# Mamba layer of a two-layer decoder: step sizes on 128 partitions, and the first loads of each block issued during the block before

## The diff under test

The setup block no longer waits for the input. `x_cols` comes in four pieces of 512 tokens with a semaphore each, and `x_rows` is issued in the next block. `mamba_dt` puts the four quarters of the tokens beside one another on 4 x 32 = 128 partitions, so each element-wise instruction covers 512 columns in place of 2048 and the scan takes two instructions in place of eight. The first buffers of the B/C weights, the head weights and the running sums become one set held over all four blocks (class `Ahead`), and their first contents are loaded one block early. The second head group's weights are also issued at the start of a heads block. The diff, cut:

```diff
@@ -83,16 +87,15 @@
 def setup_stage(nc, a, r):
 
     with ExitStack() as ctx, ExitStack() as ctx2:
-        loaded = ctx.enter_context(nc.semaphore("setup_loaded"))
         filled = ctx.enter_context(nc.semaphore("setup_filled"))
-        ctx.callback(lambda: clear(nc, (loaded, filled)))
+        ctx.callback(lambda: clear(nc, (filled,)))
         block = ctx2.enter_context(nc.Block())
 
         @block.sync
         def _(sp):
-            sp.dma_start(r.xT[:], a["xT"].rearrange("(k p) t -> p k t", p=P)).then_inc(loaded, 16)
-            sp.dma_start(r.x[:], a["x"].rearrange("(n p) e -> p n e", p=P)).then_inc(loaded, 16)
-            sp.wait_ge(loaded, 32)
+            for c in range(QUARTERS):
+                sp.dma_start(r.xT[:, :, c * QT:(c + 1) * QT],
+                             a["xT"].rearrange("(k p) t -> p k t", p=P)[:, :, c * QT:(c + 1) * QT]).then_inc(r.xT_loaded[c], 16)
 
         @block.gpsimd
         def _(pool):
...
-        mamba_dt(nc, a, r, cum_rows, dtc)
+        first = Ahead(nc, r, ctx)
+        mamba_dt(nc, a, r, cum_rows, dtc, first)
         for half in range(2):
-            mamba_bc(nc, a, r, half, cb)
-            mamba_heads(nc, a, r, half, cum_rows, dtc, cb)
...
+class Ahead:
+
+
+    def __init__(self, nc, r, ctx):
+        def sb(name, shape):
+            return ctx.enter_context(nc.sbuf_tensor(f"first_{name}", shape, F32))
+
+        def sem(name):
+            r.spent.append(ctx.enter_context(nc.semaphore(f"first_{name}")))
+            return r.spent[-1]
+
+        self.bc_w = sb("bc_w", [P, KE, 2, N])
+        self.bc_par = sb("bc_par", [P, 2, NPAR])
+        self.w_in = sb("w", [P, KE, HG, 2, HP])
+        self.w_out = sb("wo", [P, HG, E])
+        self.par = sb("par", [P, HG, NPAR])
+        self.dskip = sb("d", [P, HG])
+        self.cumb = sb("cumb", [P, HG, 2, S])
+        self.bc_loaded = sem("bc_loaded")
+        self.h_loaded = sem("h_loaded")
+        self.cums = sem("cums")
+
+    def load_bc(self, eng, a, half):
+        eng.dma_start(self.bc_w[:], a["w_bc"][half * GH]).then_inc(self.bc_loaded, 16)
+        eng.dma_start(self.bc_par[:], a["bc_par"][half * GH]).then_inc(self.bc_loaded, 16)
+
+    def load_heads(self, eng, a, half, cum_rows):
+        eng.dma_start(self.par[:], a["h_par"][half]).then_inc(self.h_loaded, 16)
+        eng.dma_start(self.dskip[:], a["d_skip"][half].partition_broadcast(P)).then_inc(self.h_loaded, 16)
+        eng.dma_start(self.w_in[:], a["w_xg"][half]).then_inc(self.h_loaded, 16)
+        eng.dma_start(self.w_out[:], a["w_out"][half]).then_inc(self.h_loaded, 16)
+        eng.dma_start(self.cumb[:].rearrange("p j u l -> p j (u l)"),
+                      cum_rows[half * HG:(half + 1) * HG, 0:2 * S].partition_broadcast(P)).then_inc(self.cums, 16)
+
+
+def mamba_dt(nc, a, r, cum_rows, dtc, ahead):
 
...
+        HB = QT // P
         wdt = sb("wdt", [P, KE, H])
-        hpar = sb("hpar", [H, 2])
-        aneg = sb("aneg", [H, 1])
-        raw = sb("dt_raw", [H, T])
...
+        hpar = sb("hpar", [P, 2])
+        aneg = sb("aneg", [P, 1])
+        raw = sb("dt_raw", [P, QT])
+        mag = sb("dt_mag", [P, QT])
+        dt = sb("dt_steps", [P, QT])
+        cum = sb("dt_cum", [P, QT])
+        ones = sb("dt_ones", [P, S])
+        ps = ctx.enter_context(nc.psum_tensor("ps_dt", [P, QT], F32))
+        pt = [ctx.enter_context(nc.psum_tensor(f"ps_dtt{i}", [P, HB, P], F32)) for i in range(2)]
...
         @block.sync
         def _(sp):
-            sp.dma_start(wdt[:], a["w_dt"].rearrange("(k p) h -> p k h", p=P)).then_inc(loaded, 16)
-            sp.dma_start(hpar[:], a["dt_par"]).then_inc(loaded, 16)
+            sp.dma_start(r.x[:], a["x"].rearrange("(n p) e -> p n e", p=P)).then_inc(r.x_loaded, 16)
+            ahead.load_bc(sp, a, 0)
             sp.wait_ge(summed, 1)
-            sp.dma_start(cum_rows, both[H:2 * H, :]).then_inc(stored, 16)
-            sp.wait_ge(stored, 16)
+            for c in range(QUARTERS):
+                sp.dma_start(cum_rows[:, c * QT:(c + 1) * QT], cum[c * H:(c + 1) * H, :]).then_inc(stored, 16)
+            sp.wait_ge(r.x_loaded, 16)
+            sp.wait_ge(stored, QUARTERS * 16)
 
         @block.tensor
         def _(pe):
             pe.wait_ge(loaded, 32)
-            for c in range(4):
+            for c in range(QUARTERS):
+                pe.wait_ge(r.xT_loaded[c], 16)
                 for k in range(KE):
-                    mm = pe.matmul(ps[c][0:H, :], wdt[:, k, :], r.xT[:, k, c * 512:(c + 1) * 512],
-                                   start=(k == 0), stop=(k == KE - 1))
+                    mm = pe.matmul(ps[c * H:(c + 1) * H, :], wdt[:, k, :], r.xT[:, k, c * QT:(c + 1) * QT],
+                                   start=(k == 0), stop=(k == KE - 1), tile_position=(0, c * H))
             mm.then_inc(prodq, 1)
-            pe.wait_ge(summed, 1)
-            for t in range(NT):
-                mm = pe.transpose(pt[t // 8][:, t % 8, :], both[:, t * P:(t + 1) * P],
-                                  r.ident[0:2 * H, 0:2 * H])
-            mm.then_inc(turned, 1)
+            for src, out, done in ((dt, pt[0], softp), (cum, pt[1], summed)):
+                pe.wait_ge(done, 2 if done is softp else 1)
+                for c in range(HB):
+                    mm = pe.transpose(out[:, c, :], src[:, c * P:(c + 1) * P], r.ident[:])
+                mm.then_inc(turned, 1)
 
         @block.scalar
         def _(act):
+            act.dma_start(wdt[:], a["w_dt"].rearrange("(k p) h -> p k h", p=P)).then_inc(loaded, 16)
+            act.dma_start(hpar[:], a["dt_par"]).then_inc(loaded, 16)
...
             dve.wait_ge(prodq, 1)
-            for c in range(4):
-                dve.tensor_scalar(raw[:, c * 512:(c + 1) * 512], ps[c][0:H, :], hpar[:, 0:1], None, ALU.add)
+            dve.tensor_scalar(raw[:], ps[:], hpar[:, 0:1], None, ALU.add)
             dve.drain()
             dve.scalar_tensor_tensor(out=mag[:], in0=raw[:], scalar=-1.0, in1=raw[:],
                                      op0=ALU.mult, op1=ALU.max).then_inc(biased, 1)
             dve.wait_ge(softp, 1)
-            dve.scalar_tensor_tensor(out=both[0:H, :], in0=raw[:], scalar=0.0, in1=mag[:],
-                                     op0=ALU.max, op1=ALU.add)
+            dve.scalar_tensor_tensor(out=dt[:], in0=raw[:], scalar=0.0, in1=mag[:],
+                                     op0=ALU.max, op1=ALU.add).then_inc(softp, 1)
             dve.wait_ge(acted, 1)
             dve.drain()
-            dve.tensor_scalar(raw[:], both[0:H, :], aneg[:, 0:1], -1.0, ALU.mult, ALU.mult)
+            dve.tensor_scalar(raw[:], dt[:], aneg[:, 0:1], -1.0, ALU.mult, ALU.mult)
             dve.drain()
-            for b in range(B):
-                sc = dve.tensor_tensor_scan(both[H:2 * H, b * S:(b + 1) * S], ones[:], raw[:, b * S:(b + 1) * S],
+            for b in range(QT // S):
+                sc = dve.tensor_tensor_scan(cum[:, b * S:(b + 1) * S], ones[:], raw[:, b * S:(b + 1) * S],
                                             0.0, ALU.mult, ALU.add)
             sc.then_inc(summed, 1)
-            dve.wait_ge(turned, 1)
-            for i in range(2):
-                dve.tensor_scalar(dtc[:, 8 * i:8 * i + 8, 0:H], pt[i][:, :, 0:H], 0.5, None, ALU.mult)
-                dve.tensor_copy(dtc[:, 8 * i:8 * i + 8, H:2 * H], pt[i][:, :, H:2 * H])
+            parts = dtc[:].rearrange("p (q c) h -> p q c h", q=QUARTERS)
+            for i, gain in enumerate((0.5, 1.0)):
+                dve.wait_ge(turned, i + 1)
+                for q in range(QUARTERS):
+                    dve.tensor_scalar(parts[:, q, :, i * H:(i + 1) * H], pt[i][:, :, q * H:(q + 1) * H], gain, None, ALU.mult)
 
...
-        w = [sb(f"bc_w{i}", [P, KE, BC, N]) for i in range(2)]
-        par = [sb(f"bc_par{i}", [P, BC, NPAR]) for i in range(2)]
+        w = [ahead.bc_w, sb("bc_w", [P, KE, BC, N])]
+        par = [ahead.bc_par, sb("bc_par", [P, BC, NPAR])]
...
-        loaded = [sem(f"bc_loaded{i}") for i in range(2)]
+        loaded = [ahead.bc_loaded, sem("bc_loaded")]
+        earlier = [half * (GH // 2) * 32, 0]
...
-            with sp.Fori(0, GH // 2) as g2:
-                for pg in range(2):
-
-                    sp.wait_ge(crossed, LEAD + (g2 * 2 + pg - 1) * (B // 2))
-                    sp.dma_start(w[pg][:], a["w_bc"][half * GH + g2 * 2 + pg]).then_inc(loaded[pg], 16)
-                    sp.dma_start(par[pg][:], a["bc_par"][half * GH + g2 * 2 + pg]).then_inc(loaded[pg], 16)
+            def load(g):
+                pg = g % 2
+                if g >= 2:
+                    sp.wait_ge(crossed, LEAD + (g - 1) * (B // 2))
+                sp.dma_start(w[pg][:], a["w_bc"][half * GH + g]).then_inc(loaded[pg], 16)
+                sp.dma_start(par[pg][:], a["bc_par"][half * GH + g]).then_inc(loaded[pg], 16)
+
+            load(1)
+            ahead.load_heads(sp, a, half, cum_rows)
+            for g in range(2, GH):
+                load(g)
...
```

(65 more changed lines are left out.)

## The computation

```python
# T = 8*256 tokens; H = 32 heads of P = 128, G = 8 groups with N = 128 states
gate, x_in, B_in, C_in, dt = split(x @ in_proj_w.T, ...)
xBC = silu(causal_conv4(concat(x_in, B_in, C_in)) + conv_b)      # per channel
dt  = softplus(dt + dt_bias)                                     # [T, 32], the step sizes
cum = cumsum(-exp(A_log) * dt, within each sequence)             # the running sums
L   = exp(cum[l] - cum[s]), l >= s                               # decay inside a sequence
y   = ((C B^T) * L) @ (dt * x_in) + D * x_in                     # per head
x   = layernorm(x + gated_rmsnorm(y, gate) @ out_proj_w.T)
```

## The kernel as it stood

| | us |
|---|---|
| median of three runs (3025.41 to 3030.62) | 3025.8 |
| the profiled execution | 3031.66 |
| its span in the profile | 3029.9 |
| TensorE matmul busy in the span | 2456.5 (81%) |
| VectorE busy | 1903.2 (63%) |
| ScalarE busy | 1594.1 (53%) |
| GpSimd busy | 933.8 (31%) |

### Profiler output for the unedited kernel

The page is one execution under the profiler, slowest core; times in us unless marked ns, Lnnn a source line. Parts: engine busy times, 40 slices in busy tenths (PEclk is TensorE's granted clock), DMA queues, the critical chain, the costliest instruction groups (busy, mean ns, idle before and its releaser), DMA issues. The chain is left out here.

```text
span 3029.9 us, 43289 instructions
## 1 busy us (share of the span) xinstructions
PE 2456.5 (81%) x12765; PEld 1546.8 (51%) x12767; DVE 1903.2 (63%) x4041; ACT 1594.1 (53%) x3562; POOL 933.8 (31%) x799
## 2 busy tenths in 40 slices
PE   4899999987999997577777955877768849699995
PEld 1456666654666665344444532333345514366663
DVE  4778888875888887788885136777444442233333
ACT  2577777755777773588894113655524410122232
POOL 0335544423545543000000021100021117455554
PEclk8899999998999998666656976999969969799997
DMA  2122122002121220740000000000010015588886
GB/s 67 36 69 42 55 58 43 15 15 63 50 63 43 55 37 28 255 146 1 1 1 34 0 19 1 1 1 1 1 25 1 1 59 175 161 196 188 196 201 153
DMA packets 127985, 193.69 MB, mean 64 GB/s; under 512 B 17697, under 2 KB 89121, under 8 KB 126497
## 3 DMA queue, kind: packets, MB, share of 16 engines
q1 hardware_dynamic: 84320, 135.37, 15.8%
q0 software_dynamic: 23616, 33.24, 5.8%
q10 hardware_dynamic: 19872, 22.90, 2.9%
HBM read 123.56 MB, written 67.91 MB: 63 GB/s over the span
## 5 line engine op out<-in xcount | busy, mean ns | idle before, releaser
L573 POOL TENSOR_TENSOR h_mix<-h_decay,cb 128x768 f32<-128x768 f32 x128 | 251.9, 1968 | 378.5 <-ACT h_decay L661 378.5
L238 DVE SCALAR_TENSOR_TENSOR h_pre<-h_px,h_par,h_pre 128x510 f32<-128x510 f32 (+2 forms) x384 | 286.5, 746 | 104.7 <-ACT h_pre L680 84.8
L2849 POOL DMA_INDIRECT moe_sums<-ex_y,ex_sidx x132 | 205.6, 1557 | 191.7 <-issue 74.8
L605 PE MATMUL h_px<-x_cols,h_w 128*128 128x512 f32 x512 | 244.3, 600 | 21.4 <-DMA h_d<-d_skip 21.4
L610 PE MATMUL h_pz<-x_cols,h_w 128*128 128x512 f32 x512 | 243.9, 599 | 8.9 <-DVE h_gate L719 8.8
L640 PE MATMUL h_po<-h_wo,h_h 128*128 128x256 f32 x1024 | 243.7, 382 | 4.1 <-issue 4.1
L692 ACT ACTIVATE h_xt<-h_pxt,h_sel 128x128 f32<-128x128 f32 x512 | 145.9, 367 | 148.4 <-PE h_pxt L629 148.4
L1242 ACT ACTIVATE xq_ex<-xq_ps,xq_nmax,xq_qs 128x512 f32<-128x512 f32 x256 | 205.4, 846 | 2.6 <-DVE xq_nmax L1298 2.5
L2912 PE MATMUL ex_pg<-ex_w,ex_xT 128*128 x528 | 189.6, 482 | 14.6 <-DVE ex_row L3034 10.9
L640 PEld LDWEIGHTS h_po<-h_wo,h_h 128*128 128x128 f32 x1024 | 185.8, 191 | 25.1 <-issue 4.7
L2969 ACT ACTIVATE ex_gate<-ex_pg 128x176 f32<-128x176 f32 x132 | 41.9, 317 | 257.9 <-DVE ex_row L3034 247.2
(11 more groups left out here) (400 smaller groups left out, 5621.1 us busy)
## 6 DMA issues: line engine op xcount, KB each, us to landing
h_cumb<-cum_rows SPq DMA_DIRECT2D x32, 1024.0 KB, 9.5
moe_tiles<-blank SPq DMA_DIRECT2D x4, 6804.0 KB, 45.4
ex_w<-moe_w SPq DMA_DIRECT2D x64, 352.0 KB
ex_xg<-moe_tiles ACTq DMA_DIRECT2D x138, 162.0 KB, 3.3
ex_wd<-moe_wd SPq DMA_DIRECT2D x64, 176.0 KB
h_w<-w_xg SPq DMA_DIRECT2D x8, 1024.0 KB, 11.7
h_wo<-w_out SPq DMA_DIRECT2D x8, 512.0 KB, 11.6
ex_back<-moe_sums SPq DMA_DIRECT2D x8, 512.0 KB, 7.7
```

Of the source, the lines that this page charges most:

```text
L238: ins = dve.scalar_tensor_tensor(out=out[:, :, back:S], in0=src[:, :, 0:S - back], scalar=par[:, at + CK - 1 - back:at + CK - back], in1=o ...
L573: pool.tensor_tensor(mix[j % 2][:], decay[j][:], cbj, ALU.mult).then_inc(matched, 1)
L605: mm = pe.matmul(px[j % 2][:].rearrange("p u l -> p (u l)"), w_in[s.pg][:, k, j, 0, :], r.xT[:, k, s.p * 2 * S:(s.p + 1) * 2 * S], start=( ...
L2849: pool.indirect_dma_start(out=r.sums[i % 2][:, :], out_offset=bass.IndirectOffsetOnAxis(ap=sidx[i][:, 0:1], axis=0), in_=y[i][:], in_offse ...
```

## Timing with the edit

Faster: a run takes 1.3% less time than it did.

The changed kernel takes 2987.46 us in the median (four runs, 2980.28 to 2993.95), the kernel before 3026.14 (3025.41 to 3030.62). The ratio is 0.9869 with a 95% interval of 0.9841 to 0.9896, a gain of about 39 us that may be 31 to 48. The time lies inside the predicted range and 2 us above the predicted figure.

What follows compares the result with a forecast made beforehand. Loads and a narrow chain were taken to set the start of TensorE's work, with no engine full there. Savings of 24 + 16 = 40 us were to turn 3025.8 into 2985.5 us, range 2976 to 2997.

Steps and rivals of the forecast that it cites:

- The start would be worth 24 us, the first B/C matmul at about 30: Setup and step sizes: the first B/C matmul comes at about 30, not 53.9, which saves 24 us.
- not at about 8: Step-size block: with only the input columns needed first and small weights landing among them, first matmul at about 8 us.
- The step-size matmuls would still take 9.8 us: Step-size block: the matmuls still take 9.8 us and end near 18.
- The chain of element-wise work and scan would fall from 18.8 to about 7 us, and store and barrier would take about 5: Behind the step-size matmuls: chain of 18.8 us falls to 7, ending at 25; running-sums store and barrier take about 5.
- The later blocks would save 6.5, 3 and 6.5 us of loading: First matmuls of the three later blocks: loading waits of some 6.5, 3 and 6.5 us go, 16 us in all.
- The work after these starts would keep its length: Work behind the blocks' first matmuls: bound by engines, matmuls busy 456.9 of 476.2 us, so its length stays.
- The range: Whole kernel: predicted 2985.5 us, range 2976 to 2997, with chance 0.96 for faster by over 0.2%.
- The forecast gain of 40 us: Whole kernel: 24 us from the start plus 16 us from the later blocks' loading, 40 us in all.
- The rival: Two heads stretches: clock 0.90 instead of 0.98 adds 81 us in all, about 3067 us; chance 0.02 for slower.

## Afterwards

### Why the prediction was right, and which of its steps were not

The main cause of the gain is that two kinds of waiting went, both in the Mamba sublayer. The start of the program is 27 us shorter: the first B/C matmul came at 26.43 in place of 53.90. With setup and step sizes put back and only the early loads kept, it came at 50.64. The early loads are worth about 25 us, some 3 of which lie at the first B/C block and so are counted in the start already: with them alone the sublayer ended 27.4 us earlier than before (1161.49 against 1188.93), and taking them out of the changed kernel made it end 23.2 us later (1159.98 against 1136.79). The two figures differ because the B/C blocks end at either clock by chance, as told at the end: with the length of these blocks set aside they are 25.3 and 25.2. Without the early loads the start alone brought 24.7 us (first B/C matmul at 29.18). The parts, 24.7 and 25.3, add up to 50.0; the whole change, read in the same way, gave 49.9. As it stands, the sublayer ended 52.1 us earlier in the first pair of traces (1188.93 and 1136.79). In a second pair, the changed kernel once more and the kernel before with nothing but four copies of the step-size parameters in DRAM, it ended 47.0 us earlier (1186.24 and 1139.22).

- *The start would be worth 24 us, the first B/C matmul at about 30.* It was worth 27.5, with errors inside that cancelled. The matmuls started at 11.30 and not at about 8: the small step-size parameters, issued behind the 2 MB of input columns and 0.5 us after the 2 MB of rows, took 7.2 us to land in place of 1.7. This fits the Trainium skill, page "DMA: Bandwidth & Descriptors", section "Queues, rings and completion order", which states that the queues of the two issuing engines share the same 16 DMA engines, and that a completion count lands only after the earlier writes of its engine, across its queues. No run here tells that rule from plain sharing of the engines.
- *The step-size matmuls would still take 9.8 us.* This step failed: they took 3.41 us. Each quarter of the tokens had been put on its own 32 columns of the array, and the four work side by side. With all four on the same columns, and everything else as changed, the matmuls took 8.52 us, the additions behind them 3.01 in place of 0.75, and the first B/C matmul came 7.6 us later. The Trainium skill, page "TensorEngine Tiling (Array Packing)", section "Key Properties", says that different tiles can load weights and multiply in parallel; the traces agree: four weight loads every 0.85 us against one before. The same page of the Trainium skill, section "Theoretical Speedup", gives up to 4x for a dimension of at most 32; at the slower of the two paces the traces show just that (0.85 us per four passes against 0.85 per pass).
- *The chain of element-wise work and scan would fall from 18.8 to about 7 us, and store and barrier would take about 5.* They took 6.95 and 4.8: right.
- *The later blocks would save 6.5, 3 and 6.5 us of loading.* They saved 6.7, 3.6 and 6.6 in one pair of traces and 6.8, 3.4 and 6.6 in another: right.
- *The work after these starts would keep its length.* This missed, on the good side: it became 7.7 us shorter in one pair of traces and 3.1 in the other. In the first pair 5.5 of it lie in the two heads stretches and 2.3 in the first B/C stretch. The part in the heads stretches belongs to the early loads, for the first one surely: less the idle time at its end it took 462.6 to 462.8 us in three traces of kernels without them and 460.2 to 460.7 in five with them. For the second it was 467.6 to 469.7 against 466.8 to 467.6, so up to 2.1 us of the difference can be scatter. TensorE's clock accounts for the first. At its start, after 10.75 us of idle time, the first four head passes took 3.78 us and the next four 2.95; after 4.03 us they took 3.40 and 1.88, as the granted clock of the first 10 us was 0.73 before and 0.85 after. At its end the last matmuls took 10.57 us before and 9.27 after, with 0.87 and 1.00 of the clock. Neither holds every time: in the second heads stretch of the kernel before the passes took 3.65 and 1.88 after 10.66 us of idle time, and one of the six ends without early loads had the full clock. The part in the B/C stretch is luck with the clock. Both kinds of ends are told below.
- *The range.* The forecast gain of 40 us fell short of what the sublayer gave by 7 to 12 us (its terms make 2985.8 us, and 2985.5 was written), and the prediction still came within 2 us of the first median: that closeness is luck. That median was from runs that spread over 14 us, and five more gave a gain of 44 us with an interval of 41 to 49, near the 47 us of the second pair of traces. The untouched rest took 1825.3 to 1848.4 us in eight traces, and the two of the old schedule (1841.0 and 1834.0) lie among the six with the change or a part of it. What makes it vary was not settled; about half of the spread is the last layer's expert loop, 452 to 465 us from its first issue of an expert's weights to its last.

The rival, that the shifted heads stretches would get less clock and the time end near 3067 us, did not come: both ran at 0.99, where they had run at 0.98 and 0.99.

### What to carry to other kernels

At every barrier, ask what the first instruction behind it waits for; if it is a transfer whose source was ready long before, a buffer that outlives the block buys back the whole landing time (16.9 us at three barriers here), and in the first heads block some clock as well. A chain on few partitions is shortened by laying independent stretches of the data on the idle partitions, and a matmul with few output rows gains too if each stretch gets columns of its own. Cutting a transfer pays only if something could use the first piece: here the smallest parameters came last, and one transfer was 1.2 us better than four.

### What had not been expected of the hardware

The end of a B/C block runs at either clock, by chance as far as these traces tell. Here are two stretches at the end of the first of the two B/C blocks, in the kernel before and in the changed kernel. The columns are from:to, length, busy time (and instructions) of TensorE's matmuls, its weight loads, VectorE, ScalarE and GpSimd, granted clock, DMA share, GB/s.

```profile
128.00:140.00 12.00, 7.53 (x26) 5.69 (x24) 4.29 (x6) 5.04 (x11) 3.96 (x5) 0.67 0.00 0
```

```profile
98.00:110.00 12.00, 7.78 (x32) 5.07 (x30) 6.86 (x10) 7.39 (x15) 5.88 (x6) 1.00 0.00 1
```

The granted clock was 0.67 in the one, a mean of its two levels of 1.2 and 2.4 GHz, and 1.00, all at 2.4 GHz, in the other. TensorE was busy for 63% and 65% of the time, after a stretch of 17 us in which it had been busy without a gap. In the second trace of the changed kernel the same end ran at 0.74 (100 to 113 us) and the block took 89.5 us in place of 87.4. So two traces of one program can differ by 2 us in such a block for this alone, and such a difference is not to be put down to a change.

The ends of the heads blocks look alike, but they go with the early loads. Two stretches at the end of the first heads block, in the kernel before and in the changed kernel:

```profile
600.00:613.00 13.00, 11.04 (x48) 9.16 (x47) 5.09 (x8) 2.47 (x7) 6.24 (x5) 0.87 0.00 0
```

```profile
561.00:574.00 13.00, 10.90 (x56) 9.02 (x54) 6.10 (x11) 3.78 (x10) 6.97 (x5) 1.00 0.00 0
```

In the three traces of kernels without early loads, five of the six ends had 0.87 of the clock; in the five traces with them all ten had 1.00. The end with 0.87 is 1.3 us longer. Why loads at a block's start should tell in the clock at its end, over 400 us later, is open.
